# A fused perceiver block: the query layernorm moved to other steps on VectorE, and the first loads issued without waits

## The chip, the core and the metric

One core of one Trainium2 chip runs the whole program. The metric is the device time of one execution in microseconds; the kernel before takes 1699.19 us (median of 3 runs, 1698.63 to 1699.52). The engines are named as the profile names them: PE is TensorE, DVE is VectorE, ACT is ScalarE, POOL is GpSimd, and SP is the engine that issues the loads and stores.

## The reference

Everything is float32, with B = 8 batches of 64 query rows and D = 2048, and 1601 context rows per batch. The block has three residual parts:

```
x = x + xattn(layernorm(x), ctx)      # softmax(q ctx^T) ctx, per batch, no projections
x = x + attn(layernorm(x), w_q, w_k, w_v, w_o)   # 32 heads, 8 key/value heads, causal
x = x + ffn(layernorm(x), A_w, B_w, Wq_w, keys)  # 64 experts of rank 8, top 16
```

The layernorm is (x - mean) / sqrt(var + 1e-5) over the row. Only the first part, the cross-attention, is touched here.

## The kernel before

The cross-attention comes first (about 590 us) and the two other parts, called the decoder in the code, follow. All engines run the same list of steps, `t = 0` to `ALL_STEPS - 1` (69 steps), each with its own instruction stream; semaphores alone tie them together.

A batch has 8 steps: its keys come in two halves (`x` = 0 with 833 rows and `x` = 1 with 768 rows), and each half is worked in 4 steps of 512 of the 2048 columns. A step has four chunks `u` of 128 columns. For each chunk PE transposes the raw context (L623) into one of two PSUM units. ACT copies columns 0 to 511 of it (L442) and DVE the rest (L577) into `xa_ct`, and PE then adds the chunk to the scores (L664, L668). Chunk n may only be transposed when chunk n - 2 has been copied out (L618, L619). Between a step's transposes and its scores PE does the product of the probabilities with the raw context of the half before (L690).

DVE works through its queue in the order of the code. In each step it first makes the four copies (L574 to L580), with the side copies of transposed probabilities or queries where there are some. In step `at` = 0 to 7 of a batch (`at = t % 8`) it also has:
- the row maxima for the softmax when a half has its scores (`maxima`, at = 0 and 4), and the row total (at = 1);
- for the batch before, one group of 512 output columns in each of at = 1, 2, 3, 4: `rescale` (L532, waits for PE's product), `fold` (L538, waits for a copy by ACT of the rescaled bank), `finish` (L548, adds the residual into `xa_xr`). One step later comes `out_row_stats` of that group (L556), and after the last group a chain of eleven small dependent operations (`out_links`);
- for the batch after, the layernorm of the queries in `xa_xq`: row statistics of one column group each in at = 2, 3, 4, 5 (L480), a chain of eleven small links in at = 5 and 6 (L486 and L213 to L219), four normalisations in at = 6 (L490). PE transposes the new queries in at = 7 (L635).

SP issues the loads. A piece is one column group of one half: 128 x 6 x 512 floats in 1.57 MB, for `x` = 0 with 65 more rows in two small transfers. In the beginning it loads the query rows of batch 0, then the eight pieces of batch 0; from the third on, each waits until the piece two before it has landed. The query rows of batch 1 go out after the fourth piece, when PE has transposed the first queries (`first_q_done`), and the residual rows `xa_xr` after the eighth. DVE waits for the query rows of the batch after (`xq_in`) ahead of their first row statistics.

Of the kernel before, what the change touches and what calls it, by code (L numbers as in the profile page):

```python
# [16 lines left out]
NCOL = D // 512  # L17
# [15 lines left out]
HALVES = 2  # L33
# [14 lines left out]
ALL_STEPS = E_LAST + 5  # L48
# [51 lines left out]
def groups_before(t, ago):  # L100

    return GROUPS_AT.get(t - ago, [])
# [35 lines left out]
    return next(chunk_no(t, u) for (t, u), v in SIDE.items() if (what, h, j) in v) + 1  # L138


STATS_AT, CHAIN_AT, NORM_AT = (2, 3, 4, 5), (5, 6), 6
OUT_END = {b: GROUP_STEP[HALVES * b + 1, NCOL - 1] for b in range(B - 1)}
OUT_LINKS_AT = {OUT_END[b] + 1: b for b in range(B - 2)}
OUT_NORM_AT = {OUT_END[b] + 2: b for b in range(B - 2)}
# [77 lines left out]
def cross_attention(nc, stack, x_rows, ctx, x1, x1_norm, ps, ident, ident_ready, x1_tiles, x1_ahead, row_bn,  # L222
# [3 lines left out]
    loads = ((0, 6, 0, 128), (6, 7, 0, 64), (6, 7, 64, 1)), ((0, 6, 0, 128),)  # L226
# [15 lines left out]
    def sem(name):  # L242
        return stack.enter_context(nc.semaphore(name))
# [8 lines left out]
    xr = sb("xa_xr", [LQ, D])  # L252
# [30 lines left out]
    raw_in = [[sem(f"xa_raw_in{x}{c}") for c in range(NCOL)] for x in range(HALVES)]  # L283
    xq_in = sem("xa_xq_in")
    xr_in = sem("xa_xr_in")
# [74 lines left out]
    def cross_sync(sp, aside):  # L360
        def load_piece(b, x, c):
            for k0, k1, p0, p in loads[x]:
                sp.dma_start(raw[x][p0:p0 + p, c, k0:k1, :], keys_of(b, x, c, k0, k1, p0, p)).then_inc(raw_in[x][c], 16)

        def load_rows(b, dst, s):
            sp.dma_start(dst[:], x_rows[b * LQ:(b + 1) * LQ, :]).then_inc(s, 16)

        load_rows(0, xq, xq_in)
        order = [(x, c) for x in range(HALVES) for c in range(NCOL)]
        for n, (x, c) in enumerate(order):  # L370
            if n >= 2:
                px, pc = order[n - 2]
                sp.wait_ge(raw_in[px][pc], 16 * len(loads[px]))
            load_piece(0, x, c)
            if n == NCOL - 1:
                sp.wait_ge(first_q_done, 1)
                load_rows(1, xq, xq_in)
        load_rows(0, xr, xr_in)
        for t in range(ALL_STEPS):
            if t and t % (HALVES * PER) == 0:  # L380
                b = t // (HALVES * PER)
                if b + 1 < B:
                    sp.wait_ge(t_done, chunk_no(t, 0))
                    load_rows(b + 1, xq, xq_in)
            for h, c in groups_before(t, 1):
                b, x = divmod(h, HALVES)
                both(sp, pv_done, group_over(h, c))
                if b + 1 < B:
                    load_piece(b + 1, x, c)
                elif x == 0 and c == 0:  # L390
                    for i in range(NCOL):
                        sp.wait_ge(stored[i], 16 * (B - 1))
                    sp.dma_start(x1_tiles[RT - 1][0:LQ, :], x1[(B - 2) * LQ:(B - 1) * LQ, :]).then_inc(sixth_in, 16)
                elif x == 0 and c == 1:
                    sp.wait_ge(norm_stored, 16 * (B - 2))
                    for r in range(RT - 1):
                        sp.dma_start(x1_ahead[r][:], x1_norm[r * P:(r + 1) * P, :]).then_inc(ahead_in[r], 16)
            for h, c in groups_before(t, 1):
                b, x = divmod(h, HALVES)
                if x == 1 and b + 1 < B:  # L400
                    sp.wait_ge(finished, NCOL * b + c + 1)
                    sp.dma_start(x1[b * LQ:(b + 1) * LQ, column(c)], xr[:, column(c)]).then_inc(stored[c], 16)
            if t in STORE_AT:
                b = STORE_AT[t]
                sp.wait_ge(out_norm, b + 1)
                sp.dma_start(x1_norm[b * LQ:(b + 1) * LQ, :], xr[:]).then_inc(norm_stored, 16)
            if t in NEXT_AT:
                b = NEXT_AT[t]
                if b < B - 2:
                    sp.wait_ge(norm_stored, 16 * (b + 1))  # L410
                for c in range(NCOL):
                    sp.wait_ge(stored[c], 16 * (b + 1))
                load_rows(b + 1, xr, xr_in)
            if t in WEIGHT_LOAD_AT:
                aside(sp, WEIGHT_LOAD_AT.index(t))
# [54 lines left out]
    def cross_vector(dve):  # L470
# [8 lines left out]
        def row_stats(c):  # L479
            ins = dve.bn_stats(bn[:, c, :], xq[:, column(c)])  # L480
            if c == NCOL - 1:
                link(ins)
# [6 lines left out]
        def normalize(c):  # L489
            ins = dve.tensor_scalar(xq[:, column(c)], xq[:, column(c)], mv[:, 0:1], rs_w[:, 0:1], ALU.subtract, ALU.mult)  # L490
            if c == NCOL - 1:
                ins.then_inc(q_ready, 1)
# [24 lines left out]
        def row_total(b):  # L517

            dve.wait_ge(e_ready, 3 * (b + 1))
            dve.wait_ge(sums_ready, b + 1)  # L520
            dve.wait_ge(alpha_ready, 2 * (b + 1))
            link(dve.tensor_scalar(sums[:, 0:1], row_sum[0:LQ, 0:1], sum_low[:, 0:1], sum_odd[:], ALU.add, ALU.add))
            link(dve.tensor_scalar(sums[:, 1:2], row_sum[0:LQ, 1:2], sum_low[:, 1:2], None, ALU.add))
            link(dve.tensor_scalar(total[:, 0:1], sums[:, 0:1], alpha[0:LQ, :], sums[:, 1:2], ALU.mult, ALU.add))
            link(dve.reciprocal(total[:, 1:2], total[:, 0:1]))

        def rescale(h, c):
            b = h // HALVES
            both(dve, pv_done, group_over(h, c))
            dve.wait_ge(first_out, NCOL * b + c + 1)  # L530
            bank = group_bank(h, c)
            dve.scalar_tensor_tensor(out=bank, in0=acc[:, column(c)], scalar=alpha[:, 0:1], in1=bank,  # L532
                                     op0=ALU.mult, op1=ALU.add).then_inc(rescaled, 1)

        def fold(h, c):
            bank = group_bank(h, c)[0:LQ, :]
            dve.wait_ge(low_ready, NCOL * (h // HALVES) + c + 1)
            dve.tensor_tensor(bank, bank, low[:, c % 2, :], ALU.add).then_inc(folded, 1)  # L538

        def finish(h, c):  # L540
            b = h // HALVES
            dve.wait_ge(folded, NCOL * b + c + 1)
            if c == 0:
                dve.wait_ge(xr_in, 16 * (b + 1))
            home = xr[:, column(c)] if b < B - 1 else x1_tiles[RT - 1][LQ:P, column(c)]
            if b == B - 1 and c == 0:
                dve.wait_ge(sixth_in, 16)
            dve.scalar_tensor_tensor(out=home, in0=group_bank(h, c)[0:LQ, :], scalar=total[:, 1:2],  # L548
                                     in1=xr[:, column(c)], op0=ALU.mult, op1=ALU.add).then_inc(finished, 1)
# [21 lines left out]
        for t in range(ALL_STEPS):  # L571
            h, i = t // PER - 1, t % PER
            b, at = divmod(t, HALVES * PER)
            for u in chunks_at(t):  # L574
                dve.wait_ge(t_done, chunk_no(t, u) + 1)
                if t < STEPS:
                    ins = dve.tensor_copy(ct[:, u, 512:width(t)], ps_t[:, u % UNITS, 512:width(t)])  # L577
                for dst, src in side_copies(t, u):
                    ins = dve.tensor_copy(dst, src)
                ins.then_inc(second_copied, 1)  # L580
            if i == 0 and 0 <= h < STAGES:
                maxima(h)
            if i == 1 and h > 0 and h % HALVES == 1:
                row_total(h // HALVES)
            for gh, c in groups_before(t, 1):
                if gh % HALVES == 1 and gh // HALVES != B - 2:
                    out_row_stats(gh // HALVES, c)
            if t in OUT_LINKS_AT:
                some(out_links(), 11)
                dve.tensor_scalar(out_rs[:, 4:5], out_mv[:, 0:1], out_rs[:, 0:1], -1.0,  # L590
                                  ALU.mult, ALU.mult).then_inc(out_stats, 1)
            if b < B - 1:
                if at == STATS_AT[0]:
                    dve.wait_ge(xq_in, 16 * (b + 2))
                if at in STATS_AT:
                    row_stats(at - STATS_AT[0])
                if at == CHAIN_AT[0]:
                    norm = layernorm_links()
                if at in CHAIN_AT:
                    some(norm, 6)  # L600
                if at == NORM_AT:
                    for c in range(NCOL):
                        normalize(c)
            for gh, c in groups_before(t, 0):
                if gh % HALVES == 1:
                    rescale(gh, c)
                    fold(gh, c)
                    finish(gh, c)

    def cross_tensor(pe):  # L610
        pe.wait_ge(ident_ready, 2)
# [1117 lines left out]
```

## Time and profile before

| | us |
|---|---|
| median of 3 runs | 1699.19 |
| profiled execution, whole | 1699.52 |
| its span, first to last instruction | 1697.6 |
| PE busy | 1660.1 |
| DVE busy | 565.7 |
| ACT busy | 494.1 |
| POOL busy | 372.2 |
| mean granted TensorE clock | 0.996 |

The span is that of the profiled execution, and the time around it (1.9 us) is what its whole time has beside. A busy share is a mean over stages with different limits. Matmuls are pipelined and their ends are modelled, so it is the starts in the chain that tell whether PE waited. "issue" in a row is time for which the profile shows no releaser. The rows of the trace that the argument uses stand in a section of their own below.

### The profile page before, as it was taken

What the parts mean: (1) busy time and instruction counts of PE and PEld (TensorE: products, weight loads), DVE (VectorE), ACT (ScalarE), POOL (GpSimd) and SP (SyncE); (2) the same over time, 40 slices, a digit from 0 to 9 for tenths busy, and PEclk for the clock granted to TensorE, in tenths of its full rate; (3) what the DMA queues carried; (4) which work ended last, traced back from release to release, by engine and by line L of the source; (5) the groups of instructions that cost most, each with busy time, mean ns of one, the idle gap of its engine ahead of it and who ended that gap; (6) DMA issues with size and microseconds to landing.
All of it is one profiled execution on the core that took longest, in us unless ns stands there. A gap on an engine that the chain in (4) does not pass through costs nothing.

```text
span 1697.6 us, 22145 instructions
## 1 busy us (share of the span) xinstructions
PE 1660.1 (98%) x9037; PEld 1228.0 (72%) x9037; DVE 565.7 (33%) x1192; ACT 494.1 (29%) x706; POOL 372.2 (22%) x95
## 2 busy tenths in 40 slices
PE   7999999999999979999999999999999999999999
PEld 5565565655555458878888888888888888887877
DVE  3464645556464350102203013012022031248423
ACT  2433433443443332221221312212212212322221
POOL 0000000000011003334344343343443443350010
PEclk9999999999999989999999999999999999999999
DMA  9457576675765415233233222323223243220023
GB/s 339 142 202 217 187 236 195 207 236 180 246 233 193 168 53 174 75 100 99 74 99 91 82 95 78 99 84 89 93 86 93 84 141 89 83 99 26 25 75 124
DMA packets 178885, 224.56 MB, mean 132 GB/s; under 512 B 4240, under 2 KB 102544, under 8 KB 176048
## 3 DMA queue, kind: packets, MB, share of 16 engines
q1 hardware_dynamic: 178816, 223.56, 41.1%
q8 instruction: 52, 0.85, 0.2%
q14 instruction: 17, 0.14, 0.0%
HBM read 212.54 MB, written 11.01 MB: 132 GB/s over the span
## 4 chain that ended last, share of the span: by engine, by line
PE 96%; DVE 2%; ACT 1%; issue 0%; DMA 0%; SPq 0%; DVEq 0%
PE ps L742 19%; PE ps L744 19%; PE ps L743 19%; PE ps L623 12%; PE ps L690 11%; PE ps L664 10%; PE ps L1466 2%; PE ps L1580 1%; PE ps L1487 1%; PE ps L635 1%; PE ps L1435 0%; DMA xa_raw_a<-in_ctx 0%; PE ps L668 0%; PE ps L1473 0%; PE ps L638 0%
## 5 line engine op out<-in xcount | busy, mean ns | idle before, releaser
L1050 POOL TENSOR_TENSOR w_lo<-raw,w_hi 128x2048 fp32r<-128x2048 f32 x75 | 345.1, 4602 | 640.2 <-ACT w_hi L1102 640.2
L742 PE MATMUL ps<-h_hi,w_hi 128*128 128x512 f32 x800 | 316.5, 396 | 0.0
L744 PE MATMUL ps<-h_hi,w_lo 128*128 128x512 f32 x800 | 311.8, 390 | 0.0
L743 PE MATMUL ps<-h_lo,w_hi 128*128 128x512 f32 x800 | 311.5, 389 | 0.0
L1286 DVE TENSOR_TENSOR rows<-rows,ps 128x512 f32<-128x512 f32 x128 | 88.0, 687 | 427.6 <-PE ps L744 427.6
L742 PE MATMUL ps<-w_hi,o_hi 128*128 128x512 f32 x528 | 208.7, 395 | 6.1 <-ACT sa_q_t L1137 4.1
L1102 ACT ACTIVATE w_hi<-raw 128x2048 fp32r<-128x2048 f32 x75 | 143.6, 1914 | 240.3 <-PE ps L744 240.3
L442 ACT ACTIVATE xa_ct<-ps 128x512 f32<-128x512 f32 x256 | 153.0, 599 | 187.2 <-PE ps L623 116.3
L744 PE MATMUL ps<-w_hi,o_lo 128*128 128x512 f32 x528 | 206.3, 391 | 0.0
L743 PE MATMUL ps<-w_lo,o_hi 128*128 128x512 f32 x528 | 206.1, 390 | 0.0
L577 DVE COPY xa_ct<-ps 128x321 f32<-128x321 f32 (+1 forms) x256 | 117.4, 459 | 211.8 <-PE ps L623 136.9
L664 PE MATMUL ps<-xa_ct,xa_q_t 128*64 128x384 f32 x1024 | 184.5, 490 | 0.0
L742 PEld LDWEIGHTS ps<-h_hi,w_hi 128*128 128x128 f32 x800 | 150.3, 188 | 34.4 <-ACT sa_q_t L1137 2.0
L744 PEld LDWEIGHTS ps<-h_hi,w_lo 128*128 128x128 f32 x800 | 150.1, 188 | 32.1
L743 PEld LDWEIGHTS ps<-h_lo,w_hi 128*128 128x128 f32 x800 | 150.4, 188 | 29.9
L664 PEld LDWEIGHTS ps<-xa_ct,xa_q_t 128*64 128x64 f32 x1024 | 72.2, 137 | 69.0 <-issue 68.6
L623 PE MATMUL ps<-ident,xa_raw_a 128*128 128x128 f32 (+1 forms) x896 | 109.1, 274 | 12.6 <-DMA xa_raw_a<-in_ctx 10.7
L742 PEld LDWEIGHTS ps<-w_hi,o_hi 128*128 128x128 f32 x528 | 99.5, 188 | 29.5 <-ACT sa_q_t L1137 6.7
L1055 POOL TENSOR_TENSOR w_lo<-raw,w_hi 128x2048 fp32r<-128x2048 f32 x2 | 9.1, 4548 | 507.9 <-ACT w_hi L965 507.9
L744 PEld LDWEIGHTS ps<-w_hi,o_lo 128*128 128x128 f32 x528 | 99.5, 188 | 21.1
L743 PEld LDWEIGHTS ps<-w_lo,o_hi 128*128 128x128 f32 x528 | 99.6, 189 | 20.0
L623 PEld LDWEIGHTS ps<-ident,xa_raw_a 128*128 128x128 f32 (+1 forms) x896 | 97.1, 143 | 23.4 <-issue 14.8
(203 smaller groups left out, 1533.6 us busy)
## 6 DMA issues: line engine op xcount, KB each, us to landing
xa_raw_a<-in_ctx SPq DMA_DIRECT2D x32, 1536.0 KB
xa_raw_b<-in_ctx SPq DMA_DIRECT2D x32, 1536.0 KB, 6.6
raw<-in_L_attn_w_q SPq DMA_DIRECT2D x32, 1024.0 KB, 5.9
raw<-in_L_attn_w_o SPq DMA_DIRECT2D x30, 1024.0 KB, 5.0
raw<-in_L_attn_w_k SPq DMA_DIRECT2D x8, 1024.0 KB, 5.7
raw<-in_L_attn_w_v SPq DMA_DIRECT2D x8, 1024.0 KB, 5.7
xa_xq<-in_x SPq DMA_DIRECT2D x8, 512.0 KB, 5.2
xa_raw_a<-in_ctx SPq DMA_DIRECT2D x32, 128.0 KB
```

Of the source, the lines that this page charges most:

```text
L442: act.activation(ct[:, u, 0:512], ps_t[:, u % UNITS, 0:512], ACT.Copy).then_inc(first_copied, 1)
L577: ins = dve.tensor_copy(ct[:, u, 512:width(t)], ps_t[:, u % UNITS, 512:width(t)])
L623: ins = pe.transpose(ps_t[:, u % UNITS, k * P:k * P + p], raw[x][0:p, i, k, u * P:(u + 1) * P], ident[0:p, 0:p])
L664: ins = [pe.matmul(ps_s[side(a), bank, 0:MAIN], q, keys[:, a * MAIN:(a + 1) * MAIN], start=first, stop=last) for a in range(SIDES)]
L690: pe.matmul(group_bank(h, col)[side(a), :], pe_lhs, tile, start=start, stop=stop).then_inc(pv_done[a], 1)
L742: pe.matmul(out, hi, mov_hi, start=first, stop=False)
L743: pe.matmul(out, hi, mov_lo, start=False, stop=False)
L744: return pe.matmul(out, lo, mov_hi, start=False, stop=last)
L1050: pool.tensor_tensor(w_lo[:, n, :], raw[:, n, :], w_hi[:, n, :].bitcast(F32), ALU.subtract).then_inc(w_lo_done, 1)
L1102: act.activation(w_hi[:, n % 2, :], raw[:, n % 2, :], ACT.Copy).then_inc(w_hi_done, 1)
L1286: dve.tensor_tensor(part, part, ps_mm[:, n % 2, :], ALU.add).then_inc(wo_added, 1)
L1466: i = pe.matmul(ps_s[:, (2 * r + hp) * 2 + b2, :], q_t[:, 2 * r + b2, 2 * hp:2 * hp + 2, :], k_t[:, q0:q0 + LQ], start=True, stop=True)
```

## The change

On DVE three things differ. `rescale`, `fold` and `finish` of a step now stand ahead of `out_row_stats`, `out_links` and the query layernorm of the same step, and no longer behind them. The four row statistics of the next queries are all in at = 2, the links in at = 3 (six) and at = 4 (five), and the normalisations in at = 5 (two) and at = 6 (two). On SP the first pieces wait for nothing, the residual rows are issued between the two halves, and the query rows of batch 1 go out in step 1, behind all eight pieces. The other engines' instructions are the same.

```diff
-STATS_AT, CHAIN_AT, NORM_AT = (2, 3, 4, 5), (5, 6), 6
+STATS_AT, CHAIN_AT, NORM_AT = 2, (3, 4), (5, 6)
...
         load_rows(0, xq, xq_in)
-        order = [(x, c) for x in range(HALVES) for c in range(NCOL)]
-        for n, (x, c) in enumerate(order):
-            if n >= 2:
-                px, pc = order[n - 2]
-                sp.wait_ge(raw_in[px][pc], 16 * len(loads[px]))
-            load_piece(0, x, c)
-            if n == NCOL - 1:
+        for c in range(NCOL):
+            load_piece(0, 0, c)
+        load_rows(0, xr, xr_in)
+        for c in range(NCOL):
+            load_piece(0, 1, c)
+        for t in range(ALL_STEPS):
+            if t == 1:
                 sp.wait_ge(first_q_done, 1)
                 load_rows(1, xq, xq_in)
-        load_rows(0, xr, xr_in)
-        for t in range(ALL_STEPS):
...
+            for gh, c in groups_before(t, 0):
+                if gh % HALVES == 1:
+                    rescale(gh, c)
+                    fold(gh, c)
+                    finish(gh, c)
             for gh, c in groups_before(t, 1):
...
             if b < B - 1:
-                if at == STATS_AT[0]:
+                if at == STATS_AT:
                     dve.wait_ge(xq_in, 16 * (b + 2))
-                if at in STATS_AT:
-                    row_stats(at - STATS_AT[0])
+                    for c in range(NCOL):
+                        row_stats(c)
                 if at == CHAIN_AT[0]:
                     norm = layernorm_links()
                 if at in CHAIN_AT:
                     some(norm, 6)
-                if at == NORM_AT:
-                    for c in range(NCOL):
-                        normalize(c)
-            for gh, c in groups_before(t, 0):
-                if gh % HALVES == 1:
-                    rescale(gh, c)
-                    fold(gh, c)
-                    finish(gh, c)
+                if at in NORM_AT:
+                    for c in range(2):
+                        normalize(2 * (at - NORM_AT[0]) + c)
```

In the rows that follow, the instructions of an engine stand in the order of its queue. On DVE in batch 1, from the copies of at = 2 to those of at = 3, before (`xa_bn` holds the statistics of the next queries, `xa_out_bn` those of the finished rows):

```order
L577 COPY xa_ct<-ps 128x321 x4
L556 BN_STATS xa_out_bn<-xa_xr 64x6
L480 BN_STATS xa_bn<-xa_xq 64x6
L532 SCALAR_TENSOR_TENSOR ps<-xa_acc,xa_alpha,ps 128x512
L538 TENSOR_TENSOR ps<-ps,xa_low 64x512
L548 SCALAR_TENSOR_TENSOR xa_xr<-ps,xa_total,xa_xr 64x512
L577 COPY xa_ct<-ps 128x321 x4
```

and the same stretch of DVE's queue now (lines are two lower in the changed file):

```order
L575 COPY xa_ct<-ps 128x321 x4
L530 SCALAR_TENSOR_TENSOR ps<-xa_acc,xa_alpha,ps 128x512
L536 TENSOR_TENSOR ps<-ps,xa_low 64x512
L546 SCALAR_TENSOR_TENSOR xa_xr<-ps,xa_total,xa_xr 64x512
L554 BN_STATS xa_out_bn<-xa_xr 64x6
L478 BN_STATS xa_bn<-xa_xq 64x6 x4
L575 COPY xa_ct<-ps 128x321 x4
```

Two statistics ahead of the rescale have become five between the finish and the next step's copies. On DVE at the end of at = 4, from the maximum's last operation to the first copy of at = 5, before:

```order
L515 TENSOR_SCALAR xa_neg_max<-xa_run_max 64x1
L556 BN_STATS xa_out_bn<-xa_xr 64x6
L480 BN_STATS xa_bn<-xa_xq 64x6
L532 SCALAR_TENSOR_TENSOR ps<-xa_acc,xa_alpha,ps 128x512
L538 TENSOR_TENSOR ps<-ps,xa_low 64x512
L548 SCALAR_TENSOR_TENSOR xa_xr<-ps,xa_total,xa_xr 64x512
L577 COPY xa_ct<-ps 128x256
```

and now (`xa_rs_w` holds the links' numbers):

```order
L513 TENSOR_SCALAR xa_neg_max<-xa_run_max 64x1
L530 SCALAR_TENSOR_TENSOR ps<-xa_acc,xa_alpha,ps 128x512
L536 TENSOR_TENSOR ps<-ps,xa_low 64x512
L546 SCALAR_TENSOR_TENSOR xa_xr<-ps,xa_total,xa_xr 64x512
L554 BN_STATS xa_out_bn<-xa_xr 64x6
L219 TENSOR_SCALAR xa_rs_w<-xa_rs_w 64x1
L218 TENSOR_SCALAR xa_rs_w<-xa_rs_w 64x1
L219 TENSOR_SCALAR xa_rs_w<-xa_rs_w 64x1
L218 TENSOR_SCALAR xa_rs_w<-xa_rs_w 64x1
L219 TENSOR_SCALAR xa_rs_w<-xa_rs_w 64x1
L575 COPY xa_ct<-ps 128x256
```

The rescale stands first, and a statistic and five links have come between the finish and the copy. On SP in the beginning, from the fourth piece of the first half on, with what each waits for (`xa_raw_in` and two digits: half and column group), before:

```order
L363 DMA xa_raw_a<-in_ctx 128x6x512 [waits xa_raw_in01]
L363 DMA xa_raw_a<-in_ctx 64x512
L363 DMA xa_raw_a<-in_ctx 1x512
L366 DMA xa_xq<-in_x 64x2048 [waits xa_first_q_done]
L363 DMA xa_raw_b<-in_ctx 128x6x512 [waits xa_raw_in02]
L363 DMA xa_raw_b<-in_ctx 128x6x512 [waits xa_raw_in03]
L363 DMA xa_raw_b<-in_ctx 128x6x512 [waits xa_raw_in10]
L363 DMA xa_raw_b<-in_ctx 128x6x512 [waits xa_raw_in11]
L366 DMA xa_xr<-in_x 64x2048
```

and now:

```order
L363 DMA xa_raw_a<-in_ctx 128x6x512
L363 DMA xa_raw_a<-in_ctx 64x512
L363 DMA xa_raw_a<-in_ctx 1x512
L366 DMA xa_xr<-in_x 64x2048
L363 DMA xa_raw_b<-in_ctx 128x6x512 x4
L366 DMA xa_xq<-in_x 64x2048 [waits xa_first_q_done]
```

The residual rows have moved up and the query rows of batch 1 down to the end; the waits between the pieces are gone.

## Rows read from the trace of the kernel before

**Rows 1.** The page: busy time, share of the span and instructions of each engine.

```profile
PE 1660.1 (98%) x9037; PEld 1228.0 (72%) x9037; DVE 565.7 (33%) x1192; ACT 494.1 (29%) x706; POOL 372.2 (22%) x95
```

**Rows 2.** The page: the chain that ended last, shares by engine.

```profile
PE 96%; DVE 2%; ACT 1%; issue 0%; DMA 0%; SPq 0%; DVEq 0%
```

**Rows 3.** Windows: busy us (count) of PE, PEld, DVE, ACT, POOL; clock, DMA, GB/s.

```profile
168.60:177.40 8.80, 8.80 (x66) 5.50 (x66) 5.46 (x10) 2.99 (x5) 0.00 (x0) 1.00 0.56 196
```

**Rows 4.** The chain in order of time: start us, us, what; steps 3 and 19 to 21.

```profile
36.64 3.21 PE ps L623 x28
...
177.40 3.21 PE ps L623 x28
...
186.20 1.46 PE ps L623 x12
...
189.22 2.73 PE ps L690 x12
...
196.21 0.09 issue
196.30 0.85 PE ps L623 x6
```

**Rows 5.** Timeline of DVE in batch 2: start us, us, line, operation [idle before <-releaser].

```profile
174.66 0.76 DVE L532 SCALAR_TENSOR_TENSOR ps<-xa_acc,xa_alpha,ps 128x512 f32<-128x512 f32 x1 [1.14 <-PE ps L690]
...
176.81 0.74 DVE L548 SCALAR_TENSOR_TENSOR xa_xr<-ps,xa_total,xa_xr 64x512 f32<-64x512 f32 x1
178.30 0.49 DVE L577 COPY xa_ct<-ps 128x321 f32<-128x321 f32 x1 [0.75 <-PE ps L623]
...
185.61 0.74 DVE L548 SCALAR_TENSOR_TENSOR xa_xr<-ps,xa_total,xa_xr 64x512 f32<-64x512 f32 x1
187.04 0.42 DVE L577 COPY xa_ct<-ps 128x256 f32<-128x256 f32 x1 [0.69 <-PE ps L623]
...
192.76 0.73 DVE L532 SCALAR_TENSOR_TENSOR ps<-xa_acc,xa_alpha,ps 128x512 f32<-128x512 f32 x1
...
194.88 0.74 DVE L548 SCALAR_TENSOR_TENSOR xa_xr<-ps,xa_total,xa_xr 64x512 f32<-64x512 f32 x1
195.55 0.41 DVE L577 COPY xa_ct<-ps 128x256 f32<-128x256 f32 x1
195.88 0.28 DVE L579 COPY xa_e_t<-ps 128x128 f32<-128x128 f32 x1
...
202.80 0.25 DVE L486 BATCH_NORM_AGGREGATE xa_mv<-xa_bn 64x2 f32<-64x24 f32 x1
...
203.81 0.27 DVE L218 TENSOR_SCALAR xa_rs_w<-xa_rs_w 64x1 f32<-64x1 f32 x1
...
207.68 0.20 DVE L219 TENSOR_SCALAR xa_rs_w<-xa_rs_w 64x1 f32<-64x1 f32 x1
...
209.00 1.91 DVE L490 TENSOR_SCALAR xa_xq<-xa_xq,xa_mv,xa_rs_w 64x512 f32<-64x512 f32 x4
```

**Rows 6.** SP's issues; then issue to landing of `xa_xq` (two loads) and `xa_xr`.

```profile
16.57 0.48 SPq L366 DMA_DIRECT2D xa_xq<-in_x  x1
...
35.83 0.55 SPq L366 DMA_DIRECT2D xa_xr<-in_x  x1
...
DMA to landing us min/median/max: 5.4/7.8/10.2
...
DMA to landing us min/median/max: 10.0/10.0/10.0
```

**Rows 7.** Timeline of DVE in the beginning: the first four row statistics.

```profile
6.16 2.46 DVE L480 BATCH_NORM_STATS2 xa_bn<-xa_xq 64x6 f32<-64x512 f32 x4 [6.16 <-DMA xa_xq<-in_x]
```

**Rows 8.** After the cross-attention: a window as in rows 3, then the chain's next PE piece.

```profile
606.00:610.00 4.00, 0.00 (x0) 0.00 (x0) 3.58 (x13) 0.75 (x2) 0.00 (x0) 0.50 1.07 262
...
611.69 4.51 PE ps L1435 x20
```

**Rows 9.** Timeline of DVE after the last step: a finish and its statistic.

```profile
595.37 0.74 DVE L548 SCALAR_TENSOR_TENSOR rows<-ps,xa_total,xa_xr 64x512 f32<-64x512 f32 x1
596.15 0.69 DVE L554 BATCH_NORM_STATS2 row_bn<-rows 128x6 f32<-128x512 f32 x1
```

## The prediction

> **What bounds the kernel now.** I read the page first. TensorE (PE) is busy 98% of the span and the next engine, DVE, 33% [rows 1]; the chain that ended last is 96% PE [rows 2]. A busy share proves little for pipelined matmuls, so I went on to the chain in order of time, which goes by when matmuls start. In the cross-attention (the first 590 us) it runs from PE piece to PE piece: the transposes of the step that begins at 177.40 us take 3.21 us, product and scores follow, and the next step begins at 186.20, 8.80 us later [rows 3, 4]. One wait of 0.09 us (196.21) breaks it [rows 4], and in step 168.60 to 177.40 DVE works 5.46 of 8.80 us [rows 3]. So nothing done earlier on DVE can make PE much faster; what counts is whether DVE ever comes late. Each step has one deadline: PE fills two PSUM units with chunks 0 and 1 and may transpose chunk 2 only when ACT and DVE have copied chunk 0 out. That moment is half of the transposes into the step: 177.40 + 1.61 = 179.01 in the step from 177.40, and 186.20 + 1.46 = 187.66 in the next [rows 4]. DVE's copy of chunk 0 starts at 178.30 and takes 0.49, so with the handover of 0.14 us found below it has 0.1 us to spare; in the next step it ends at 187.04 + 0.42 = 187.46 [rows 5].
>
> I call the eight steps of one batch at = 0 to 7; in batch 2 of 0 to 7, at = 3 begins at 177.40.
>
> **What changes in a steady batch.** No instruction is added or removed on DVE. Two things move. The row statistics, rsqrt links and normalisations of the next queries go to other steps, and inside a step rescale, fold and finish (L532, L538, L548) now stand ahead of all of them. Before, the statistics ran while DVE waited for PE's product (1.14 us idle in front of 174.66 [rows 5]); now they stand behind a chain that ends when the step ends. The start of the rescale is set by PE and cannot move up, except in at = 4. So I follow DVE's queue to its next copy.
>
> End of at = 2. Finish starts at 176.81; the instruction behind a finish starts 0.67 us later (194.88 to 195.55) [rows 5], so 177.48. Then come one output statistic and four row statistics, where there was nothing. Four of them take 2.46 us [rows 7], of which 0.68 is the last: a pace of 0.60. Five end after 4 x 0.60 + 0.71 = 3.11 us, at 180.59. Copy of chunk 0: 0.49, until 181.08; PE went on 0.14 us after the copies that began at 195.55 and 195.88 (196.30 against 196.16 [rows 4, 5]), so 181.22. It could have at 179.01: a stall of 2.2 us.
>
> End of at = 3. Finish at 185.61, next instruction 186.28, one output statistic 0.60, the first six links (202.80 until 203.81 + 0.27 + 0.03) 1.31, so 188.19; copy 0.42 and handover 0.14: 188.75, against 187.69 at which PE went on: 1.06 us.
>
> End of at = 4. Here DVE was the late one already. The statistics leave from in front of the rescale at 192.76, which can move up only to the end of PE's product, 189.22 + 2.73 = 191.95, plus 0.13 of handover: 192.08, a gain of 0.68. Behind the finish come a statistic (0.60) and the last five links (207.68 to 209.00, 1.32). Net 0.60 + 1.32 - 0.68 = 1.24 us on a copy that PE was already waiting for [rows 4, 5]: 1.24 us.
>
> at = 5 to 7 get lighter: at = 5 loses the statistic and six links (1.9 us) for two normalisations, at = 6 keeps two of four. No wait stood there; I count zero. After a stall PE, ACT and DVE all shift together, and the next rescale again waits for PE, so stalls add: 2.2 + 1.06 + 1.24 = 4.5 us a batch. The three together need both a finished batch behind and a next one ahead, which batches 1 to 6 have: 6 x 4.5 = **27.0 us**. Could half of it be hidden, by ACT's copies or PE's queue? PE has no other work queued that it may pass to; each of the three has about 0.2 us of error, 4 us in all.
>
> **What changes at the start.** SP no longer waits for pieces to land. It issues all four pieces of the first half, xr, all four of the second, and only then, behind the wait for the first queries, the row load of batch 1 (xq). Before, xq was issued at 16.57 with at most two pieces ahead and landed 10.2 us later, at 26.8; the last load, xr, was issued at 35.83 and landed 10.0 us later, at 45.8 [rows 6]. A load of 0.5 MB taking 10 us says that the queue is served in about the order of issue. Now xq is last of the same 14.7 MB (three row loads of 0.52, four pieces of 1.71, four of 1.57). The bounds for its landing are 26.8 and about 47; I take 44.5, near the old end of 45.8, with a little off for the waits that go.
>
> DVE asks for xq in step 2, then does four statistics, ahead of the copies of step 3. They end at 44.5 + 2.5 = 47.0; copy 0.49 and handover 0.14 give 47.6. PE wants it at 36.64 + 1.61 = 38.25 [rows 4]: a stall of **9.4 us**. Should the first piece land later because more is queued behind it, PE's deadline moves by as much and this stall shrinks by it; I count nothing for that.
>
> The clock. In 606 to 610 us, with PE idle, the granted clock is 0.50 (1.2 GHz), and the 20 transposes from 611.69 take 4.51 us instead of 20 x 3.21 / 28 = 2.29 [rows 4, 8]. An idle time of 9 us like this one should bring the same loss once: **2.2 us** (0 if it holds). For the six stalls of 2.2 us I count none, as PE works densely around them.
>
> The end. After the last step each output statistic came 0.78 us behind its finish (595.37 to 596.15, [rows 9]), as it waits for it; now a rescale is between, at 0.67: 4 x 0.11 = **-0.4 us**. What follows cross-attention has the same instructions and waits: 0.
>
> Sum: 27.0 + 9.4 + 2.2 - 0.4 = 38.2 us. The profiled execution took 1699.5 us (span 1697.6 and 1.9 around it), 0.3 above the median of the runs, 1699.2. 1699.5 + 38.2 = 1737.7; I say **1737.5 us**, and 1731 to 1743 if the mechanism holds (0.2 us on each of 18 stalls, 3 us on the landing).
>
> **Rivals.**
> (a) The clock falls at short stalls also. For: it has two levels and cost 2.2 us when it fell [rows 4, 8]. Against: PE is dense on both sides. Six falls: 1737.7 + 6 x 2.2 = 1751 us. The Trainium skill, "TensorE: Matmul & The Clock Gate", section "A second HAM failure mode: psum-queue depth-cycling", tells of a kernel in which frequent short idles between groups of matmuls made the clock swing; by that rule this case would be likelier. No run here shows it so far.
> (b) The row load does not stand behind the pieces and lands by 27 to 34 us. For: its descriptors are few. Against: 10.2 us with two pieces ahead [rows 6]. Then neither the 9.4 nor the 2.2: 1726 us.
> (c) Only the stall at the end of at = 2 bites and the two of about 1 us are absorbed. For: both are of the size of gaps that I read within 0.2 us. Against: 196.21 shows PE waiting as soon as DVE is late [rows 4]. 6 x 2.2 + 11.6 - 0.4 = 24.4: 1724 us.
> (d) Not slower. The whole belated work is hidden, because PE reaches chunk 2 later than its records say; matmul ends are modelled. The place is the wait for chunk 0's copy, and it decides from a cover of 2.2 us a step. Then only the -0.4 stays and xq's wait would have to be covered too: 1699 us. The Trainium skill, "Perfetto Trace Analysis", its opening note, warns that matmul busy time is a bad measure since matmuls are pipelined; that is the argument for this rival. Against it: the starts are recorded, and the transposes stand at 0.115 us each throughout [rows 4].
>
> **Chances.** Forecast 0.66; (a) 0.09; (b) 0.08; (c) 0.10; (d) 0.04; the rest, 0.03, several at once or larger. The range 1724 to 1747 holds the forecast, (b) and (c), and most of a partial (a). What a measurement of this kernel can tell from no change is about 0.2%, 3.4 us. Slower by more: all but (d) and a little, 0.95; within: 0.03; faster: 0.02, as no wait on PE in the cross-attention is there to be saved.
>
> **What would show it.** Right: in each of batches 1 to 6 three waits of PE's transposes (L623) for DVE's copy, of about 2.2, 1.1 and 1.3 us; a batch of 77.4 us instead of 72.9; DVE waiting about 10 us for the row load in step 2; PE idle from about 38 to 47 us and a granted clock of 0.50 somewhere there; the decoder as before but 38 us later. Wrong: a row load that lands before 40 us, stalls under half those sizes, or a clock below full in the middle of the cross-attention.

## The result, and the profile after

The changed kernel takes 1746.05 us (median of 4 runs, 1744.11 to 1748.39), the kernel before in the same measurement 1698.91 (4 runs): a ratio of 1.0279, 95% interval 1.0261 to 1.0297. That is 47 us slower. The forecast was 1737.5 with a range of 1724 to 1747. The sign held, and so did the late copies and the late row load; what the prediction said of the clock in the middle did not. The sum was 8.6 us too small: the time lies 1 us inside the range, and above the 1731 to 1743 that the prediction gave for the case that its mechanism holds. The profiled execution took 1744.62 us with a span of 1742.4, 44.8 above the span before.

The page of the changed kernel; its lines answer to [rows 1] and [rows 2]. Lines of the changed kernel's code are two lower than before around the places of interest (the transposes are L621, DVE's copy L575).

```profile
span 1742.4 us, 22159 instructions
...
PE 1666.8 (96%) x9037; PEld 1233.6 (71%) x9037; DVE 563.5 (32%) x1192; ACT 494.1 (28%) x706; POOL 372.2 (21%) x95
...
PE 87%; DVE 7%; ACT 2%; SPq 2%; issue 1%; DMA 1%; DVEq 0%
```

No engine has more instructions (PE's busy time is 6.7 us longer for the same 9037). But the chain that ended last has lost nine points of PE and taken in DVE, ACT and SP's queue: PE now waits where it did not.

The waits of PE in the changed kernel: engine, line, tile, who was waited for; us in total, times, longest.

```profile
PE ps L621 <- DVE xa_ct L575: 30.7, 13, 10.9
PE ps L621 <- DMA xa_raw_a<-in_ctx: 10.8, 1, 10.8
PE ps L621 <- DVE xa_e_t L577: 8.6, 6, 1.4
```

Nineteen waits for DVE's copies: one of 10.9 us, and eighteen, three in each of batches 1 to 6, as forecast. The second row is the wait for the first piece, which was there before.

Batch 2 in the chain, in order of time (start us, us, what), to be held against [rows 4] and [rows 5]:

```profile
169.54 3.21 PE ps L621 x28
...
187.52 3.21 PE ps L621 x28
...
195.72 0.74 DVE xa_xr L546
196.47 0.60 DVE xa_out_bn L554
197.07 0.17 DVE xa_bn L478
...
197.59 1.86 DVE xa_bn L478 x3
199.47 0.50 DVE xa_ct L575
...
200.11 1.62 PE ps L621 x14
...
209.30 0.43 DVE xa_ct L575
...
209.87 1.51 PE ps L621 x12
...
219.01 0.42 DVE xa_ct L575
...
219.78 0.85 PE ps L621 x6
...
247.03 3.21 PE ps L621 x28
```

at = 2 begins at 187.52 and at = 3, 8.80 us later, at 196.32. PE could take chunk 2 at 197.92 and does so at 200.11, after finish, one output statistic, four row statistics and the copy: a stall of 2.2 us (forecast 2.2). at = 4 then begins at 207.35, its chunk 2 is due at 208.84 and comes at 209.87: 1.0 (forecast 1.06). The one of at = 5 comes 1.3 us late (forecast 1.24). The batch takes 77.49 us (169.54 to 247.03) instead of 72.93 in the kernel before:

```profile
168.60 3.21 PE ps L623 x28
...
241.53 3.21 PE ps L623 x28
```

But not every batch does. The last three row statistics of at = 2 recur once per batch, for batches 0 to 6:

```profile
46.64 1.87 DVE xa_bn L478 x3
118.49 1.86 DVE xa_bn L478 x3
197.59 1.86 DVE xa_bn L478 x3
275.07 1.86 DVE xa_bn L478 x3
354.18 1.86 DVE xa_bn L478 x3
433.24 1.86 DVE xa_bn L478 x3
510.73 1.86 DVE xa_bn L478 x3
```

From 118.49 to 197.59 it is 79.10 us, then 77.48, 79.11, 79.06, 77.49. Two lengths, 1.6 us apart. The windows around the stall of batch 1 and that of batch 2 tell them apart (columns as in [rows 3]; the granted clock is third from the end):

```profile
118.00:120.00 2.00, 0.80 (x9) 0.61 (x6) 2.00 (x4) 1.20 (x2) 0.00 (x0) 1.00 1.05 410
120.00:122.00 2.00, 0.99 (x5) 1.02 (x6) 1.23 (x3) 0.00 (x0) 0.00 (x0) 0.78 0.39 148
122.00:124.00 2.00, 2.00 (x13) 1.77 (x13) 0.52 (x2) 0.63 (x2) 0.00 (x0) 0.50 0.00 0
...
201.00:203.00 2.00, 2.00 (x14) 1.03 (x14) 0.98 (x2) 1.20 (x2) 0.00 (x0) 1.00 0.03 8
```

In batch 1 the granted clock falls to 0.50 (1.2 GHz) just as PE's wait ends: chunk 2 starts at 121.01, and a mean of 0.78 over 120 to 122 puts the fall at 121.1. The 14 transposes take 2.92 us instead of the 1.62 of batch 2. The clock fell like this, between 0.1 us before and 0.6 us after PE went on, in four of the six batches (14 transposes in 2.92, 1.62, 2.51, 3.01, 1.62 and 2.65 us).

The start, in the chain of the changed kernel:

```profile
29.75 16.26 DMA xa_xq<-in_x
...
48.53 0.50 DVE xa_ct L575
...
49.17 3.01 PE ps L621 x14
...
55.55 1.46 PE ps L621 x12
```

and where step 4 begins in the kernel before:

```profile
42.86 1.46 PE ps L623 x12
```

The query rows of batch 1 are issued at 29.75 and land at 46.0. SP was still handing out the pieces: with many transfers outstanding, one issue took up to 5.6 us. PE goes on at 49.17 instead of 38.3, and step 4 begins at 55.55 instead of 42.86, 12.7 us late: 10.9 of stall and 1.8 at half clock.

### The profile page after: what moved, and what is told of

It reads as the page before. It is cut to its first block, busy times and chain, and to the rows that moved or that the text cites. A ratio compares the mean times of both kernels' runs of the same rounds, so it can differ in the third digit from the quotient of the medians.

```text
span 1742.4 us, 22159 instructions
## 1 busy us (share of the span) xinstructions
PE 1666.8 (96%) x9037; PEld 1233.6 (71%) x9037; DVE 563.5 (32%) x1192; ACT 494.1 (28%) x706; POOL 372.2 (21%) x95
## 4 chain that ended last, share of the span: by engine, by line
PE 87%; DVE 7%; ACT 2%; SPq 2%; issue 1%; DMA 1%; DVEq 0%
PE ps L740 19%; PE ps L742 18%; PE ps L741 18%; PE ps L621 10%; PE ps L688 10%; PE ps L662 6%; PE ps L1464 2%; SPq L363 2%; PE ps L1578 1%; PE ps L1485 1%; DMA xa_xq<-in_x 1%; DVE ps L536 1%; DVE xa_bn L478 1%; DVE xa_xr L546 1%; ACT xa_low L458 1%
## 5 line engine op out<-in xcount | busy, mean ns | idle before, releaser
L575 DVE COPY xa_ct<-ps 128x321 f32<-128x321 f32 (+1 forms) x256 | 116.2, 458 | 229.7 <-PE ps L621 138.8
L621 PE MATMUL ps<-ident,xa_raw_a 128*128 128x128 f32 (+1 forms) x896 | 115.1, 283 | 36.9 <-DVE xa_ct L575 24.2
L621 PEld LDWEIGHTS ps<-ident,xa_raw_a 128*128 128x128 f32 (+1 forms) x896 | 102.6, 149 | 47.7 <-issue 40.2
L621 PE MATMUL ps<-ident,xa_raw_b 128*128 128x128 f32 x768 | 102.4, 278 | 15.6 <-DVE xa_e_t L577 8.6
```

What stands on the lines that cost most here:

```text
L621: ins = pe.transpose(ps_t[:, u % UNITS, k * P:k * P + p], raw[x][0:p, i, k, u * P:(u + 1) * P], ident[0:p, 0:p])
```

## The experiments

Two theories stood at this point. A: the parts are independent, and the loss has four terms: 27.4 us for late copies, 1.6 us for each of the longer stalls at which the clock falls, 12.7 us at the start, and what chance adds. B: the two parts share a cost, or the clock fell in the middle only because it had fallen at the start. Further rivals: the slow stretches have another cause than PE's idle time; the start is lost to dropping the waits between pieces and not to the place in the queue; the order inside the step alone, or the new steps alone, carry the middle. Each median stands beside that of the kernel before from the same measurement.

**DVE's change alone.** SP's loads as before:

```diff
-        for c in range(NCOL):
-            load_piece(0, 0, c)
-        load_rows(0, xr, xr_in)
-        for c in range(NCOL):
-            load_piece(0, 1, c)
+        order = [(x, c) for x in range(HALVES) for c in range(NCOL)]
+        for n, (x, c) in enumerate(order):
...
```

> Only the change on DVE; SP loads as before. Theory A (the parts are independent: three late copies a batch, 4.57 us in the changed kernel's trace, in six batches, 27.4 us, plus 1.6 us for each of the six longer stalls at which the granted clock fell, four in that trace): 1698.9 + 27.4 + 6.4 = 1732.7 us, between 1729 and 1736 by the number of falls. Theory B (the late row load at the start and DVE's late copies share a cost, or the clock fell in the middle because of the fall at the start): no fall of the clock in the middle, 1726 us.

Measured 1733.54 us against 1699.15, ratio 1.0195 (1.0181 to 1.0209): theory A's 1732.7. The clock falls in the middle without any stall at the start; the chain shows the 14 transposes behind the six longer stalls:

```profile
108.92 1.62 PE ps L623 x14
186.40 2.58 PE ps L623 x14
265.50 3.01 PE ps L623 x14
344.52 1.62 PE ps L623 x14
422.00 2.65 PE ps L623 x14
501.10 3.01 PE ps L623 x14
```

Four again, in other batches than in the changed kernel. So theory B falls.

**SP's change alone**, DVE as before:

```diff
-            if n >= 2:
-                px, pc = order[n - 2]
-                sp.wait_ge(raw_in[px][pc], 16 * len(loads[px]))
...
+        for t in range(ALL_STEPS):
+            if t == 1:
+                sp.wait_ge(first_q_done, 1)
+                load_rows(1, xq, xq_in)
```

> Only the change on SP; DVE as before. Theory A: the query rows of batch 1 land at 46.0 us as in the changed kernel, one statistic instead of four stands between them and the copy, so PE goes on at 46.0 + 0.6 + 0.5 + 0.14 = 47.3 instead of 38.3, 9.0 us, plus 1.8 for the clock at half speed: 1709.7 us. Theory B (the row load would be asked for late enough with DVE's old order): under 1702 us.

Measured 1712.79 against 1699.15, ratio 1.0081 (1.0066 to 1.0096). The stall was as expected, the time 3.1 us more. The rows land at 46.2 and one statistic suffices to hold the copies:

```profile
46.24 0.69 DVE L478 BATCH_NORM_STATS2 xa_bn<-xa_xq 64x6 f32<-64x512 f32 x1 [11.94 <-DMA xa_xq<-in_x]
...
PE ps L621 <- DVE xa_ct L575: 9.1, 1, 9.1
```

Of the 13.8 us between the spans, 9.1 are this wait and some 2.7 the slow clock behind it (step 4 begins at 54.72, 11.9 us late). About 3 us arose later: the decoder took 784.7 us between its first and last attention scores, against 781.8 before, and one of these matmuls took 421 ns, where 323 was the longest before. The granted clock was 0.50 there from 701.5 to 708.3 us, which the kernel before does not have. PE's nearest wait, of 0.7 us, ends at 698.8, and the kernel before has one like it without a fall; why the clock fell here stays open.

The two parts alone cost 34.4 and 13.6 us, together 48.0, where the changed kernel lost 47.1: they add up, as theory A has it.

**The changed kernel with the query rows early**:

```diff
         for c in range(NCOL):
             load_piece(0, 0, c)
+        sp.wait_ge(first_q_done, 1)
+        load_rows(1, xq, xq_in)
         load_rows(0, xr, xr_in)
...
-            if t == 1:
-                sp.wait_ge(first_q_done, 1)
-                load_rows(1, xq, xq_in)
```

> The changed kernel with one edit: the query rows of batch 1 go out behind the first half's four pieces, ahead of the residual rows and the second half; no waits between pieces. Theory A (the place in the queue is the cause): they land by about 27 us, PE does not wait in step 3, and the time is that of the DVE change alone, 1732.7 us. Rival (dropping the waits between pieces is the cause, by contention or a queue that is full): PE still waits in step 3, 1744 us.

Measured 1730.67 against 1699.15, ratio 1.0190 (1.0173 to 1.0207): the time of DVE's change alone, within the spread of the runs (1728.7 to 1734.3 here, 1729.5 to 1734.1 there; the clock fell at three of the six longer stalls here). The rows land 11.7 us after their issue at 16.09, at 27.8, and step 3 is without a stall. Its 14 transposes and the next follow at once:

```profile
37.24 1.58 PE ps L620 x14
38.86 1.63 PE ps L620 x14
```

No piece waits for another to land here either. The place in the queue cost the 12.7 us at the start, and dropping the waits cost nothing that shows.

**The order inside the step taken back**, the new steps kept (SP as before):

```diff
-            for gh, c in groups_before(t, 0):
-                if gh % HALVES == 1:
-                    rescale(gh, c)
...
                         normalize(2 * (at - NORM_AT[0]) + c)
+            for gh, c in groups_before(t, 0):
+                if gh % HALVES == 1:
+                    rescale(gh, c)
...
```

> DVE with the new steps for the query layernorm, but rescale, fold and finish at the end of the step as before; SP as before. Theory A (late is what stands behind the finish): nothing stands there. The four statistics delay the rescale by 0.6 us, inside the 0.75 us that DVE idles ahead of its next copy; the five links in step at = 4 replace a statistic of 0.6 and make the copy 0.73 us late: 6 x 0.73 = 4.4 us, 1703.3 us. Rival (four statistics and the early links are too much wherever they stand): 1726 to 1733 us.

**The steps taken back**, the order inside the step kept (SP as before):

```diff
-STATS_AT, CHAIN_AT, NORM_AT = 2, (3, 4), (5, 6)
+STATS_AT, CHAIN_AT, NORM_AT = (2, 3, 4, 5), (5, 6), 6
...
```

> DVE with rescale, fold and finish ahead of the rest of the step, but the query layernorm in its old steps; SP as before. Theory A: two statistics stand behind the finish in at = 2, 3 and 4, copies late by 0.30, 0.35 and 0.52 us, 1.17 us a batch, 7.0 us: 1705.9 us, and no fall of the clock. Rival (the order inside the step alone carries the loss): 1726 to 1733 us.

Measured 1703.89 against 1699.10 for the first, ratio 1.0027 (1.0018 to 1.0037), and 1705.74 for the second, 1.0040 (1.0024 to 1.0055). Expected were 1703.3 and 1705.9. Neither half of DVE's change carries the loss: 4.8 and 6.6 us, together 11.4, where both at once cost 34.4. Statistics in front of the rescale lie in an idle time of DVE; few statistics behind the finish nearly fit before the next copy. Only many operations behind the finish do not. PE's waits in the two kernels, first the order taken back:

```profile
PE ps L623 <- DVE xa_e_t L579: 4.2, 5, 0.8
PE ps L623 <- ACT xa_ct L442: 1.1, 1, 1.1
```

then the steps taken back:

```profile
PE ps L623 <- ACT xa_ct L442: 4.1, 6, 0.7
PE ps L623 <- DVE xa_ct L577: 3.9, 12, 0.4
```

The first shows one stall a batch of 0.8 us in at = 5 (the one in batch 6, of 1.1, is put down to ACT; PE waited 0.4 us there in the kernel before too). The second shows twelve of at most 0.4 us and six of 0.7. I had expected 0.30, 0.35 and 0.52. The last came a little longer and is put down to ACT's copy; why ACT's and not DVE's I did not settle.

**Filler in PE's longer wait**, on top of DVE's change alone:

```diff
             n = chunk_no(t, u)
+            if u == 2 and t % (HALVES * PER) == 3 and PER * HALVES <= t < PER * HALVES * (B - 1):
+                for _ in range(14):
+                    pe.transpose(ps_s[:, 1, 0:P], ident[:], ident[:])
             if n >= UNITS:
```

> The change on DVE alone, and 14 transposes of the identity into a free PSUM bank ahead of chunk 2 of the fourth step of batches 1 to 6, where PE waits 2.2 us; they add work that nothing uses and take 1.6 us at full clock. Theory A (the idle time makes the clock fall, 1.6 us a fall): granted clock 1.00 through the cross-attention, 27.4 us over the kernel before, 1726.3 us. Rival (the slow stretch behind the wait has another cause): unchanged against the DVE change alone, 1732.7 us, or above it.

Measured 1725.75 against 1699.15, ratio 1.0160 (1.0146 to 1.0174), 7.8 us less than without the filler. More work made the kernel faster. Of four falls of 1.6 us, 6.4 were to be expected; in the two traces PE is also 1.7 us earlier at the first of these stalls already (107.24 against 108.92), as the clock came up sooner at the start. The stretch from the stall of batch 3 on, first without the filler, then with it:

```profile
264.00:270.00 6.00, 4.50 (x22) 3.39 (x24) 2.71 (x6) 1.20 (x2) 0.00 (x0) 0.72 0.22 83
```

```profile
261.00:267.00 6.00, 5.33 (x35) 2.94 (x34) 2.73 (x6) 1.20 (x2) 0.00 (x0) 1.00 0.15 56
```

Clock 0.72 without and 1.00 with it, and all six groups of 14 transposes now take 1.62 or 1.63 us. That the clock fell because PE was idle is thereby shown; which of the six stalls it takes is not. What stays over the kernel before, 26.6 us, is about the late copies by themselves (27.4 in the trace of the changed kernel).

**Filler in the kernel before.** Its own two waits at the hand-over to the decoder had brought the clock down [rows 8]. First filler there alone, in the waits of 1.6 and 7.8 us:

```diff
+                if q == 0 and r >= 2:
+                    keep_busy(10 if r == 2 else 60)
                 if q == 0 and r == 2:
```

> The kernel before with 10 and 60 transposes of the identity, which nothing uses, in PE's two waits at the hand-over to the decoder (1.6 and 7.8 us). If PE's idle time there makes the clock fall: granted clock 1.00 from 606 to 616 us, the 20 transposes behind it 2.3 instead of 4.5 us, 1698.9 - 2.2 = 1696.7 us. Rival (nothing gained, since DVE and ACT set the pace there): 1698.9 us.

Then also at the start (`keep_busy(n)` is n transposes of the identity into a free bank):

```diff
+        keep_busy(18)
+        pe.wait_ge(xq_in, 16)
+        keep_busy(30)
...
             ins.then_inc(first_q_done, 1)
+            keep_busy(8)
```

> As the kernel with filler at the hand-over, and also 18, 30 and 8 filler transposes at the start, while PE waits for the first piece and for the first queries. If matmuls ahead of the first piece bring the clock up: the first pieces' 14 transposes take 1.6 instead of 3.0 us, the second step begins 3.4 us earlier, in all 1698.9 - 5.6 = 1693.3 us. Rival (the first steps are set by the landing of the rows and by DVE's layernorm): 1696.7 us.

Measured 1695.44 against 1699.10 for the first, ratio 0.9980 (0.9971 to 0.9989), and 1693.85 for both, 0.9973 (0.9964 to 0.9982). Both beat both kernels. The first gained 3.7 us where 2.2 were expected. The clock stayed up at the hand-over (1.00 from 606 to 614 us), and PE reaches the decoder's first attention scores 2.4 us sooner, 0.5 of which it had from the start. The rest has another place: the kernel before has a second fall of the clock, near its end, which this one does not have. A wait and a window (columns as in [rows 3]) of the kernel before:

```profile
PE ps L742 <- DVE ff_z L1349: 2.0, 1, 2.0
...
1630.00:1650.00 20.00, 17.99 (x82) 14.51 (x81) 4.75 (x7) 4.26 (x7) 2.57 (x2) 0.91 0.27 100
```

and the same window with the filler at the hand-over:

```profile
1630.00:1650.00 20.00, 17.99 (x91) 14.67 (x90) 5.83 (x9) 3.62 (x6) 1.29 (x1) 1.00 0.15 54
```

In the kernel before the wait ends at 1642.9, and from 1643.5 to 1646.9 the clock is 0.50, at a cost of some 1.7 us. The kernel with filler has the same wait and no fall. The changed kernel, without any filler, has no fall there either, so the filler is not shown to be the cause.

In the profile of the kernel with both fillers the first pieces run at full speed and step 1 begins at 20.63 instead of 24.19:

```profile
10.86 1.65 PE L631 MATMUL ps<-ident,xa_raw_a 128*128 128x128 f32 x14 [0.80 <-DMA xa_raw_a<-in_ctx]
...
20.63 3.21 PE ps L631 x28
```

against 3.01 us for the same 14 before. The trace gives 3.6 us for the start against the kernel before, and 3.1 against the kernel with the one filler (23.69), whose clock came up a little sooner by itself; the medians of the two kernels with filler are 1.6 apart. Eight of the eleven runs with both fillers had a mean granted clock of 0.999 or 1.00 and took 1691.8 to 1694.0 us, less than any run with the one filler (1694.6 to 1696.2); three had 0.997 and took 1696.7 to 1697.2. Where the clock was lost in those three no trace shows.

## Why the prediction was right, and where it was wrong

The reading that PE has one deadline a step, chunk 0's copy, was right, and so was following DVE's queue from the finish to that copy. The three stalls were 2.2, 1.06 and 1.24 by the prediction, 2.2, 1.0 and 1.3 in the trace; a batch of 77.4 was forecast and 77.49 found where the clock held. The two halves taken back by turns landed within 0.6 us of what the same arithmetic gave.

The step that failed is in the paragraph on the clock: "For the six stalls of 2.2 us I count none, as PE works densely around them." The clock fell at four of six, 1.6 us each, 6.4 us. "A clock below full in the middle of the cross-attention" stands among the prediction's own signs of being wrong. It was rival (a), had 9 in 100, and was priced at 2.2 a fall for all six; in fact it is an event with a chance, four of six here and in DVE's change alone, three of six with the query rows early. The Trainium skill, "TensorE: Matmul & The Clock Gate", section "A second HAM failure mode: psum-queue depth-cycling", tells of another kernel in which short idles between groups of matmuls came often enough to make the clock swing; the traces agree that short waits can do it, with a granted clock of 0.50 behind waits of 2.2 us. I had [rows 8] as the only fall and took its long idle time for a condition. The trace of the kernel before had the counterexample: a fall behind a wait of 2.0 us between dense matmuls, in the window from 1630 to 1650 us shown above. The prediction left it out. The same wait stands in all ten kernels traced, and the clock fell behind it in seven.

Mis-sized terms: the row load landed at 46.0, not 44.5 (+1.5 us), since dropping SP's waits did not speed up the queue, which was busy without gaps before as well. The fall of the clock at the start cost 1.8, not 2.2. At the end of the cross-attention the -0.4 was a misreading: only the first rescale moved up, later on a finish and the next statistic are still 0.78 us apart, and from the first rescale (639.44) to the start of the last statistic it is 13.33 us against 13.47: -0.1. 27.4 + 6.4 + 12.7 - 0.1 = 46.4; the span grew by 44.8. The difference is clock luck behind the cross-attention: PE reaches the decoder's first attention scores 46.9 us later, but its last transposes of raw only 44.9 later, because between 1630 and 1650 us the kernel before had a granted clock of 0.91 that the changed kernel did not have at any such place.

Rival (b) is refuted by the 10.9 us wait, (c) by the eighteen waits, (d) by the waits and the time. That the range held the time was close, and with a fall at all six stalls it might not have.

## What to carry to other kernels

In a step that repeats, ask of every moved instruction what stands behind it in its queue before the deadline of the engine that bounds. An instruction in front of a wait for that engine is free as long as it fits into the wait; the same instruction behind the work that the wait releases is paid in full once the slack there is used up. The row load here landed by its place among what was outstanding (27.8 us behind four pieces, 46.0 behind eight), so a small load that is needed early goes out ahead of large ones that are needed late. And where PE must wait for a microsecond or two, price the clock also: work for nothing in the gap can be cheaper than the gap.

## What the runs showed of the hardware

- Behind a wait of 2.2 us between dense stretches of PE the granted clock fell in 11 of 18 cases (4, 4 and 3 of six in three kernels), at a cost of about 1.6 us each, and behind one wait of 2.0 us near the end in seven of ten kernels; behind the waits of 1.1 and 1.4 us in the same batches it never fell. With 14 transposes in the gap, 0.7 us of waiting was left and it fell in none of six. What decides between the cases is not shown.
- SP's issue of a load takes longer with more outstanding: where the first pieces went out without waits, single issues took up to 5.6 us (changed kernel) and 10.4 us (query rows early), against 1.4 at most in the kernel before in the same stretch.
- The eight pieces and three row loads, 14.7 MB in all, landed at about the same time whether they were issued two at a time or all at once: the last at 45.8 us before and at 46.0 after.
